# Rotating queries and keys with dimensions on partitions in the expert-attention stage

**Trace summary.** How to read it: one execution, slowest core, us unless ns; L and a number is a source line. 1 busy time by engine, 2 the same in 40 slices (tenths; PEclk the granted TensorE clock), 3 DMA queues, 4 the chain that set the end, 5 groups by cost and what they waited for, 6 DMA issues and landing times. The chain is left out here.

```text
span 2989.5 us, 59638 instructions
## 1 busy us (share of the span) xinstructions
PE 2838.9 (95%) x23361; PEld 1970.0 (66%) x23361; DVE 2442.9 (82%) x4174; ACT 1569.7 (53%) x3741; POOL 1245.9 (42%) x1407
## 2 busy tenths in 40 slices
PE   7999999998799999999999999999799999999998
PEld 4777777776355555555555555555688888888887
DVE  7888888887688888888888888887788888888886
ACT  6777777777344445444444444444334344343443
POOL 2443443443255555555555555556122122221222
PEclk9999999999899999999999999999899999999999
DMA  3111111110101101101000010103988788787882
GB/s 112 49 35 54 48 37 53 48 36 20 33 31 35 34 26 35 34 31 34 31 21 34 31 34 25 35 27 112 229 190 200 169 204 201 176 202 182 192 200 68
DMA packets 94872, 250.21 MB, mean 84 GB/s; under 512 B 10240, under 2 KB 55936, under 8 KB 78208
## 3 DMA queue, kind: packets, MB, share of 16 engines
q1 hardware_dynamic: 94592, 246.39, 32.2%
HBM read 210.70 MB, written 35.65 MB: 82 GB/s over the span
## 5 line engine op out<-in xcount | busy, mean ns | idle before, releaser
L111 PE MATMUL b_shared<-expert_weights,b_srcT 128*128 128x512 f16 (+1 forms) x4032 | 904.0, 376 | 53.3 <-DVE b_mixed L1084 39.9
L111 PEld LDWEIGHTS b_shared<-expert_weights,b_srcT 128*128 128x128 f16 x4032 | 378.7, 98 | 499.1 <-DVE b_mixed L1084 66.3
L111 PE MATMUL c_acc<-output_weights,c_scaled 128*128 128x256 f16 x4096 | 679.2, 273 | 0.0
L111 PE MATMUL c_acc<-expert_weights,c_scaled 128*128 128x256 f16 x2048 | 559.8, 273 | 4.4 <-DVE c_scaled L1624 4.4
L1736 ACT CAST c_scaled<-c_gated 128x1024 f16<-128x1024 f32 x256 | 259.1, 1012 | 497.4 <-DVE c_gated L1617 284.8
L925 POOL TENSOR_TENSOR b_partial<-b_mixed 128x512 f32<-128x512 f32 x256 | 369.7, 1445 | 240.2 <-DVE b_mixed L1084 225.7
L317 POOL TENSOR_SCALAR a_probs<-a_probs,a_inv_sum 128x256 f32<-128x256 f32 x512 | 257.7, 523 | 440.2 <-DVE a_inv_sum L380 440.2
L1223 ACT ACTIVATE b_probs<-b_pair,b_neg_max 128x256 f32<-128x256 f32 x512 | 239.2, 475 | 379.8 <-DVE b_neg_max L1091 379.8
L111 PEld LDWEIGHTS c_acc<-output_weights,c_scaled 128*128 128x128 f16 x4096 | 401.8, 98 | 48.9 <-issue 0.3
L1624 DVE TENSOR_TENSOR c_scaled<-c_gated,c_scaled 128x1024 f16<-128x1024 f32 x256 | 312.2, 1220 | 97.4 <-ACT c_scaled L1736 93.2
L1084 DVE TENSOR_TENSOR b_mixed<-b_shared,b_gate 128x512 f32<-128x512 f32 x512 | 344.3, 682 | 0.8 <-PE b_shared L111 0.8
(11 more groups left out here) (138 smaller groups left out, 4768.2 us busy)
## 6 DMA issues: line engine op xcount, KB each, us to landing
expert_weights<-gateT_scratch SPq DMA_DIRECT2D x256, 512.0 KB, 11.7
headsT_scratch<-b_headsT SPq DMA_DIRECT2D x64, 256.0 KB, 2.4
expert_weights<-headsT_scratch SPq DMA_DIRECT2D x32, 512.0 KB, 11.4
a_raw_next<-in_b_weights SPq DMA_DIRECT2D x16, 656.0 KB, 4.0
b_raw_next<-in_c_wo SPq DMA_DIRECT2D x16, 512.0 KB, 4.2
a_x_in<-in_x SPq DMA_DIRECT2D x16, 256.0 KB, 3.0
a_ctx_raw<-in_ctxT SPq DMA_DIRECT2D x16, 256.0 KB, 4.3
a_mask<-in_mask SPq DMA_DIRECT2D x16, 256.0 KB, 2.8
```

The costliest lines, as they stand in the source:

```text
L111: mm = nc.tensor.matmul(out, lhs(a), rhs(b), start=(first and n == 0), stop=(last and n == len(PASSES) - 1))
```

**Timings so far.**

| | before |
|---|---|
| median of 3 runs | 2991.36 us |
| the profiled execution, its own time | 2991.25 us |
| span of the profile | 2989.5 us |
| TensorE (PE) busy over the span | 2838.9 us, 95% |
| VectorE (DVE) busy | 2442.9 us, 82% |
| ScalarE (ACT) busy | 1569.7 us, 53% |
| GpSimd (POOL) busy | 1245.9 us, 42% |
| PE projections on shared banks, 128x512 (L111) | x4032, mean 376 ns |
| DVE gate multiply "mixed" (L1084) | x512, mean 682 ns |
| granted TensorE clock, mean | 0.991 |

**Computes.**

```python
def _rope(x):                      # NROT = 32 of the 64 dimensions are rotated
    xr, xp = (x[..., :NROT], x[..., NROT:])
    half = NROT // 2
    inv = BASE ** (-jnp.arange(half, dtype=jnp.float32) / half)
    ang = jnp.arange(x.shape[2], dtype=jnp.float32)[:, None] * inv[None, :]
    cos, sin = (jnp.cos(ang), jnp.sin(ang))
    x1, x2 = (xr[..., :half], xr[..., half:])
    xr = jnp.concatenate([x1 * cos - x2 * sin, x1 * sin + x2 * cos], -1)
    return jnp.concatenate([xr, xp], -1)

def _gate(x, Wsel):
    s = jax.nn.sigmoid(jnp.einsum('bsd,hed->bhse', x, Wsel))
    _, idx = jax.lax.top_k(s, K)
    mask = jax.nn.one_hot(idx, E, dtype=s.dtype).sum(-2)
    return s * mask

def _moe_attn(x, Wq, Wk, Wv, Wo, Wsel_v, Wsel_o):
    q = _rope(jnp.einsum('bsd,hdp->bhsp', x, Wq))
    k = _rope(jnp.einsum('bsd,hdp->bhsp', x, Wk))
    gv = _gate(x, Wsel_v)
    v = jnp.einsum('bsd,bhse,hedp->bhsp', x, gv, Wv)
    att = jax.nn.softmax(jnp.einsum('bhsp,bhtp->bhst', q, k) / np.sqrt(P), axis=-1)
    o = jnp.einsum('bhst,bhtp->bhsp', att, v)
    go = _gate(x, Wsel_o)
    return jnp.einsum('bhsp,bhse,hepd->bsd', o, go, Wo)
```

**Change tried.** Queries and keys of one pair of heads are projected in one job directly with the head dimensions on partitions (12 matmuls of 256 columns in place of 6 of 512), three steps ahead. ScalarE copies the result to SBUF ("plain"). Four SBUF-to-SBUF transfers of 16 partitions each bring the partner rows of the rotation to their partitions ("crossed"). VectorE multiplies the projection by the cosines, GpSimd the partner rows by the sines, VectorE adds the two, and ScalarE and VectorE split the sum into high and low part. TensorE's transposes of queries and keys and the rotation by tokens are gone. The masks of the gates ("chosen", "order", "place") are float16, and the steps of making gates stand at other places.

```diff
-        cos_sb = sb("cos", [P, ST, NROT])
-        sin_sb = sb("sin", [P, ST, NROT])
-        qk = sb("qk", [P, 2, ST, H * DH])
+        cos_sb, sin_sb = sb("cos", [P, 2 * S]), sb("sin", [P, 2 * S])
+        plain = sb("plain", [P, 2, 2 * S])
+        crossed = sb("crossed", [P, 2, 2 * S])
+        turned = sb("turned", [P, 2, 2 * S])
...
-        scratch = sb("scratch", [P, 3, 2 * G * E])
+        chosen_of = sb("chosen", [P, 2, 2 * G * E], F16)
+        rest_of = sb("rest", [P, 2 * G * E])
...
-            turned = [("qkT", g + 2, 0, 0)] if g + 2 < STEPS else []
-            order += values_of[0:2] + turned + values_of[2:4] + extra_jobs(g)
+            ahead = [("qk", g + 3, 0, 0)] if g + 3 < STEPS else []
+            order += values_of[0:2] + ahead + values_of[2:4] + extra_jobs(g)
...
+            def cross(g):                                   # SyncE
+                sp.wait_ge(copied, g + 1)
+                if g >= 2:
+                    sp.wait_ge(rotated, g - 1)
+                settle(sp, t)
+                for lo in (0, DH):
+                    for a, b in ((lo, lo + M), (lo + M, lo)):
+                        sp.dma_start(crossed[a:a + M, g % 2, :], plain[b:b + M, g % 2, :])\
+                            .then_inc(crossed_loaded[g % 2], 16)
...
+            def scale_crossed(g):                           # GpSimd
+                pool.wait_ge(crossed_loaded[g % 2], 64 * (g // 2) + 64)
+                nc.gpsimd.tensor_tensor(crossed[:, g % 2], crossed[:, g % 2], sin_sb[:], ALU.mult)\
+                    .then_inc(crossed_scaled, 1)
...
                 sum_experts(g)
+                if g + 2 < STEPS:
+                    scale_crossed(g + 2)
                 values_low(g)
...
+            def along(g):                                   # VectorE
+                dve.wait_ge(copied, g + 1)
+                b = number["qk", g, 0, 0] % 4
+                nc.vector.tensor_tensor(turned[:, g % 2], shared[b][:], cos_sb[:], ALU.mult).then_inc(jobs_free[b], 1)
+
+            def across(g):
+                dve.wait_ge(crossed_scaled, g + 1)
+                wait_read(dve, "qk", g, 0, 0)
+                nc.vector.tensor_tensor(turned[:, g % 2], turned[:, g % 2], crossed[:, g % 2], ALU.add).then_inc(rotated, 1)
+
+            def qk_low(g):
+                dve.wait_ge(qk_high, g + 1)
+                low_part(nc, qk_parts(g)[LO], turned[:, g % 2], qk_parts(g)[HI]).then_inc(qk_split, 1)
...
                 between(g, 0)
+                if g + 2 < STEPS:
+                    across(g + 2)
                 if ahead:
                     mix(g + 1, 0, 1)
-                if g + 2 < STEPS:
-                    job_low(qk_parts(g + 2), "qkT", g + 2, 0, 0)
+                if g + 3 < STEPS:
+                    along(g + 3)
                 if ahead:
                     mix(g + 1, 1, 0)
                 between(g, 1)
+                if g + 2 < STEPS:
+                    qk_low(g + 2)
                 if ahead:
                     mix(g + 1, 1, 1)
                 between(g, 2)
...
+            def copy_qk(g):                                 # ScalarE
+                b = wait_done(act, "qk", g, 0, 0)
+                if g >= 2:
+                    act.wait_ge(crossed_loaded[g % 2], 64 * (g // 2))
+                nc.scalar.copy(plain[:, g % 2], shared[b][:]).then_inc(copied, 1)
+
+            def qk_high_part(g):
+                act.wait_ge(rotated, g + 1)
+                if g >= 2:
+                    act.wait_ge(score_done, g - 1)
+                nc.scalar.copy(qk_parts(g)[HI], turned[:, g % 2]).then_inc(qk_high, 1)
...
                 if g + 2 < STEPS:
-                    job_high(qk_parts(g + 2), "qkT", g + 2, 0, 0)
-                if s == 1:
+                    qk_high_part(g + 2)
+                if g + 3 < STEPS:
+                    copy_qk(g + 3)
+                if s == 0:
...
+            def project_qk(g):                              # TensorE
+                i, j = g // PAIRS, g % PAIRS
...
+                b = wait_free(pe, "qk", g, 0, 0)
+                for a in range(2):
+                    for c in range(DC):
+                        mm = product(nc, shared[b][:, a * S:(a + 1) * S], lambda k: w_cols[:, k, 2 * j + a, c, OQ:OS],
+                                     lambda k: srcT[:, i % 2, k, c, :], c == 0, c == DC - 1)
+                mm.then_inc(jobs_done[b], 1)
...
-            def turn_qk(g):
...
-                for a in range(2):
-                    for st in range(ST):
-                        mm = nc.tensor.transpose(shared[b][:, a * S + st * P:a * S + (st + 1) * P],
-                                                 qk[:, a, st, j * P:(j + 1) * P], t.ident[:])
...
-                if g + 2 < STEPS:
-                    turn_qk(g + 2)
+                if g + 3 < STEPS:
+                    project_qk(g + 3)
```

More of the change, by code:

```diff
@@ L728, in phase_expert_attention @@
         srcT = sb("srcT", [P, 2, 2, DC, S], F16)
-        cos_sb = sb("cos", [P, ST, NROT])
-        sin_sb = sb("sin", [P, ST, NROT])
-        qk = sb("qk", [P, 2, ST, H * DH])
+        cos_sb, sin_sb = sb("cos", [P, 2 * S]), sb("sin", [P, 2 * S])
+        plain = sb("plain", [P, 2, 2 * S])
+        crossed = sb("crossed", [P, 2, 2 * S])
+        turned = sb("turned", [P, 2, 2 * S])
         qkT = sb("qkT", [P, 2, 2, 2, S], F16)
         gate = sb("gate", [P, 2, 2, G * E])
-        scratch = sb("scratch", [P, 3, 2 * G * E])
-        rot = sb("rot", [P, 2, ST * HH * NROT])
-        rot_a, rot_b = (rot[:, n].rearrange("p (t h d) -> p t h d", t=ST, h=HH) for n in range(2))
+        chosen_of = sb("chosen", [P, 2, 2 * G * E], F16)
+        rest_of = sb("rest", [P, 2 * G * E])
         best = sb("best", [P, 2, 2 * G])
-        place = sb("place", [P, 2 * G])
+        place = sb("place", [P, 2 * G], F16)
         row_sum = sb("row_sum", [P, 2, ST, H])
@@ L776, in extra_jobs @@
             names = []
[L777 to L785, removed]
+            if s == 0 and i + 1 < B:
+                names.append(("xT", i + 1, 0, 0))
+            if s == 1 and i + 1 < B:
+                names.append(("sel", i + 1, 0, 0))
             if s == 7:
@@ L788, in extra_jobs @@
             return names
-        order = [("xT", 0, 0, 0)] + [("p", 0, unit, st) for unit in range(2) for st in range(ST)]
-        order += [("sel", 0, 0, 0), ("qkT", 0, 0, 0), ("qkT", 1, 0, 0)]
-        order += [("p", 0, 2, 0), ("p", 0, 2, 1), ("p", 0, 3, 0)] + [("v", 0, k, st) for k in range(2) for st in range(ST)]
+        order = [("xT", 0, 0, 0), ("qk", 0, 0, 0), ("sel", 0, 0, 0), ("qk", 1, 0, 0), ("qk", 2, 0, 0)]
+        order += [("v", 0, k, st) for k in range(2) for st in range(ST)]
         for g in range(STEPS):
             values_of = [("v", g + 1, k, st) for k in range(2) for st in range(ST)] if g + 1 < STEPS else []
-            turned = [("qkT", g + 2, 0, 0)] if g + 2 < STEPS else []
-            order += values_of[0:2] + turned + values_of[2:4] + extra_jobs(g)
+            ahead = [("qk", g + 3, 0, 0)] if g + 3 < STEPS else []
+            order += values_of[0:2] + ahead + values_of[2:4] + extra_jobs(g)
         number = {name: n for n, name in enumerate(order)}
-        split_number = {name: n for n, name in enumerate(x for x in order if x[0] in ("xT", "qkT"))}
         jobs_done = [sem(f"jobs_done{n}") for n in range(4)]
@@ L875, in _ @@
             sp.dma_start(sin_sb[:], rope["sin"]).then_inc(rope_loaded, 16)
+            sp.wait_ge(crossed_cleared, 2)
+            settle(sp, t)
+            for g in range(2):
+                cross(g)
             load_next(0)
@@ L878, in _ @@
             store_src(1)
+            cross(2)
             for i in range(B):
@@ L882, in _ @@
                 for s in range(PAIRS):
-                    if s == 0 and i + 2 < B:
+                    if s == 0 and 0 < i < B - 1:
+                        store_src(i + 1)
+                    if s == 1 and i + 2 < B:
                         sp.wait_ge(src_stored[i % 2], 16 * (i // 2) + 16)
@@ L941, in values_low @@
                 nc.gpsimd.tensor_tensor(v[:, LO], summed[:, :, 2, :], v[:, HI], ALU.subtract).then_inc(v_ready, 1)
+            def scale_crossed(g):
+                pool.wait_ge(crossed_loaded[g % 2], 64 * (g // 2) + 64)
+                nc.gpsimd.tensor_tensor(crossed[:, g % 2], crossed[:, g % 2], sin_sb[:], ALU.mult)\
+                    .then_inc(crossed_scaled, 1)
+            for n in range(2):
+                nc.gpsimd.memset(crossed[:, n], 0.0).then_inc(crossed_cleared, 1)
+            pool.wait_ge(crossed_cleared, 2)
             rstd_of(0)
-            rstd_of(1)
+            pool.wait_ge(rope_loaded, 32)
+            scale_crossed(0)
+            scale_crossed(1)
             for k in range(2):
                 sum_halves(0, k)
+            rstd_of(1)
             for g in range(STEPS):
@@ L953, in _ @@
                     sum_halves(g + 1, 0)
-                if s == 0 and i + 2 < B:
+                if s == 2 and i + 2 < B:
```

(118 more changed lines are left out.)

41 lines of the change are left out of this document (15 added, 26 removed).

**Estimate beforehand.** TensorE sets the pace before; after, a loop through GpSimd, VectorE and ScalarE of about 10.0 us bounds six steps of eight, TensorE's 10.5 two. Some 10.1 us average, 0.25 to 0.3 less times 128, gives 2955 us, range 2912 to 2984.

**Effect.** Slower: a run takes 2.1% more time than it did.

The kernel after takes 3056.27 us (median of 4 runs, 3052.62 to 3057.78), the kernel before 2991.72 us beside it. The ratio is 1.0214, 95% interval 1.0196 to 1.0233: 65 us slower, where a gain of 36 us was forecast.

A forecast was written before the change was run, and what follows sets the result against it.

The forecast's parts named there:

- the sum of the loop: Expert attention, from one step's last gate multiply to the next: 3.9 + 1.45 + 0.92 + 1.2 + 2.5, about 10.0 us.
- TensorE's 10.5: Pace of about 10.5 us for the two steps with the gate logits or the turning of the next input.
- rises little: VectorE's total work: one more multiply, a cheaper rotation and lighter masks, no size in us given.
- forecast 5.35: Last gate multiply to the sine multiply's end: GpSimd's adds end 3.9 us later, then the multiply of about 1.45.
- 32 to 38: Total gain in us: 0.25 to 0.3 us less a step than now, times 128 steps.
- A loop through the other engines: Expert attention: this loop takes part of the 77 us that TensorE would give back, setting six steps of eight.
- the forecast's rival: GpSimd and VectorE hold each other up, or transfers land late: loop 10.6 us, about 3025 us; chance of slower 0.10.
- The transfers hid: The small transfers have some 6 us between copy and use and should hide.
- The four transposes: Queries and keys on TensorE, removed from each step: 0.60 us, 77 us over 128 steps if TensorE stayed the limit.
- counted as lighter: Masks on VectorE, named among the reasons its work rises little; no size given.

**Why the prediction was wrong.**

**Main cause.** The change made VectorE wait, in each of the 128 steps, for a copy on ScalarE that stood behind four exponents and a cast. With the copy in front of the last two exponents and the cast, and nothing else changed, the kernel took 2956.6 us in place of 3056.3, which is 32 us less than the kernel before; VectorE's wait in front of the cosine multiply fell from 1.17 to 0.05 us a step. With the copy moved only in front of the cast it took 3004.4 us. The granted clock of TensorE is no rival: its mean was 0.985 in the kernel after and 0.986 with the early copy (0.991 before the change), though the two are 100 us apart.

**Why that wait costs so much.** It closes a loop: row maxima on VectorE, exponents, cast and copy on ScalarE, cosine multiply and the rest of the step on VectorE, then the gate work, and the next row maxima. All of it is in series. Six of the eight steps of a sequence last 8.04 us plus whatever VectorE does between its last gate multiply and the low part of the probabilities, to 0.01 us. There the change put the gate work, 2.0 to 5.7 us in each of five steps. Steps 3, 4 and 5 took 11.7, 13.7 and 11.3 us where they had taken 9.6, 9.6 and 10.5; in the kernel before most of the gate work in step 4 stood between the gate multiplies, and TensorE was busy for all 9.58 us of the step. The bunching needs the loop to cost this much: with the gate work spread as before and the copy left late the kernel took 3029.6 us, 27 us less, and with the copy early it was 8 us slower spread than bunched. With the early copy the loop without that work is some 6.95 us, so step 4 with its 5.65 us still lasts 12.6. Why spreading the work costs 8 us then stays open; TensorE's weight loads for the scores wait longer for queries and keys (27.4 us after 3.6 in 600 us).

**The step that failed** is the sum of the loop: six of eight steps were to run at 10.0 us, the other two at TensorE's 10.5. Six steps do run at a loop, but at another one: 8.04 us plus 1.6 to 5.7 us of VectorE's work at the end of the step, 11.1 us on average. The sum followed one path into the copy, GpSimd's adds, the sine multiply and the add of the partner rows, with 2 x 0.60 us for the cast and the copy right behind them. It left out the second path into the same copy, the exponents that wait for the row maxima, and with it the gate work that stands ahead of the row maxima. It took the total of VectorE's work, which "rises little" (81 us were measured), as the measure of what that work costs, where in a loop its place counts.

**Where a number came out by chance.** In a step with 2.0 us of gate work the last gate multiply ended at 1515.25, GpSimd's sine multiply at 1520.41 (5.2 us, forecast 5.35) and the next last multiply at 1525.31, a loop of 10.06 us where 10.0 was forecast. That agreement is luck. The add of the partner rows ended at 1521.14, but the cast started at 1521.68, when the last exponent was done: GpSimd's path alone would have given about 9.5 us (an estimate from these times, with 1.1 us for cast and copy and 2.5 for the last four instructions). The path did not decide: with the sine multiply cut to one column the steps with this gate work kept their 10.07 us, and the kernel took 3031.6 us, 25 us less, mostly because gate work no longer met that multiply. The early copy's 2956.6 us lie near the forecast 2955 by chance as well: its steps last from 8.9 to 12.6 us. Also, six steps at 10.0 and two at 10.5 make 10.12 us on average, 0.21 below 10.34 and so 28 us in all, where the forecast wrote 32 to 38.

**What it had right.** A loop through the other engines does take the place of TensorE in six of eight steps, and TensorE sets the other two (9.55 and 10.47 us, busy all the time). GpSimd and VectorE do hold each other up, as the forecast's rival said, though in the gate work and not in the loop that it named. The transfers hid, as forecast: GpSimd's multiply never waited for them, and they took 2.0 us from issue to landing (median).

**A term that was mis-sized.** The four transposes that the change removes were taken as 0.60 us a step, their busy time, or 77 us in all. TensorE's timeline in the kernel before shows how far the next matmuls start behind them:

```profile
1501.46 0.60 PE L1332 MATMUL b_shared<-ident,b_qk 128*128 128x128 f32 x4
1501.90 1.46 PE L111 MATMUL b_shared<-expert_weights,b_srcT 128*128 128x512 f16 x6
```

It is 0.44 us, which times 128 is 56 us and not 77. With the early copy, where TensorE is again busy 95% of the span, its busy time over the span is 2794.6 us after 2838.9: 44 us less.

**The masks.** The float16 masks were counted as lighter; yet gate work took 16.8 us of VectorE a sequence after 14.0 before (busy time of its groups, 117.9 and 98.1 us, over seven sequences between 1300 and 1900 us). The type isn't why: with float32 masks the kernel took 7 us more (12 by the ratios), and the same instruction took 1.26 us with both. Where it stands is. A combine of two SBUF tensors (L1042) took 1.64 us as the fourth instruction behind the last gate multiply, where it started at 1527.36 while an add of GpSimd ran from 1526.85 to 1528.45. In the kernel before it stood first behind that multiply and began just before the add; then it took 0.68 us and the add 1.65 in place of 1.27:

```profile
1507.51 0.68 DVE L1017 SCALAR_TENSOR_TENSOR b_scratch<-b_scratch,b_gate 128x512 f32<-128x512 f32 x1
...
1507.67 1.65 POOL L925 TENSOR_TENSOR b_partial<-b_mixed 128x512 f32<-128x512 f32 x1 [2.20 <-DVE b_mixed L1084]
```

With the change and the gate work spread as before it took 0.68 us again, and the add 1.65.

The Trainium skill ("SBUF — State Buffer", section "SBUF: two separate sides") says that a VectorE instruction with two SBUF inputs and a GpSimd instruction that reads SBUF take one port pair in turn: the one that starts first has it for its whole length, and the other blocks. The trace agrees: whichever of the two came second here was the longer one, the combine by 0.96 us or the add by 0.38. The gate multiplies, which read PSUM, kept 0.68 us. The only gain by type was the product of mask and order, 0.41 us for 0.69. The Trainium skill ("VectorE: DVE Perf Modes", section "What auto-detection actually checks") wants every tensor at 16 bits with step 1 or -1 for the doubled rate of two-input operations. The trace agrees: the comparison with "place", one value repeated over eight elements, took 0.69 us in float16 with the gate work spread, as it did in float32 before.

**What to carry to other kernels.**

When a change adds a hop through another engine, look at what stands ahead of the hop in that engine's queue and what that waits for; every path into the hop belongs to the sum, not only the new one. An in-order engine that waits once per step for something its own earlier result releases has made a loop, and in a loop every instruction costs its full time wherever the engine's busy share stands (83% here). Put the producer of a wait as early in its queue as its inputs allow before judging the change: here the projection was in PSUM at 1529.6 us and its copy started at 1533.9. To find such a loop, take from every step the engine's work at one place; if the rest comes out the same each time (8.04 us here), that rest is the loop.

**What the runs showed of the hardware that was not expected.**

Matmul busy time overstates what a short group costs: four transposes show 0.60 us of busy time but the next group starts 0.44 us after them. Which of two instructions on the shared SBUF ports grows longer depends on which starts first. GpSimd's 128x512 add of the experts took 1.27 us beside gate multiplies that read PSUM, 1.65 us when a combine of two SBUF tensors on VectorE had started 0.16 us before it, and up to 2.18 us behind a low part of 128x1024 that VectorE took from two SBUF tensors; when the add had started first, the same combine took 1.64 us for 0.68. So moving an instruction to another place changed its length, and its neighbour's, without any change of work.
